# Three convolutions of a batch made into one of seven taps, in a four-stage network kernel

## What was changed

C2, C3 and C4 of a batch become one convolution of seven taps (slot `Y`, once for each super), whose 32 by 32 weights are made on the chip for each batch. `WA` multiplies the weights of layer 3 with those of layer 4 (scaled by style on GpSimd, slot `WV`) into five taps, VectorE scales them into `wp`, `WB` multiplies them with those of layer 2 into seven, and ScalarE copies them to `wm`. The two positions at each end of a row are still computed layer by layer in small matmuls (`EA`, `EB`, `EC`), with small VectorE operations between them; `XE` on GpSimd copies the end columns of `x2`. `const_tensor` and `const_vector` make the combined bias. The slots stand at other places in the four steps. Before the loop one super is done whole, where the kernel before did C1 twice, C2 and C3 twice and C4 once; the load of `x` comes after the loads for the preparation, ScalarE prepares before it handles the attention weights, and the table of coefficients is made for the first stage alone, the other three after step 1. The diff, cut; the removed bodies of C2, C3 and C4 stand in the kernel above.

```diff
...
+EXPERTS_PE = ("1", "B2", "B1", "B3", "2", "WL", "BB")
+SIGNS_PE = ("1", "B3", "B1", "B4", "2", "B5", "B2")
+EVEN_LATENT = (("1", "NF.0", "NF.1") + parts("Q0", 0, 3) + ("V3", "Q0.3") + parts("O3", 0, 15) + ("S0",)
+               + parts("O3", 15, 24) + ("2",) + parts("Q1", 0, 3) + ("V0", "Q1.3") + parts("O0", 0, 15)
                + ("S1",) + parts("O0", 15, 24))
...
+ODD_LATENT = (("1",) + parts("Q2", 0, 3) + ("V1", "Q2.3") + parts("O1", 0, 9) + ("2",)
               + parts("O1", 9, 15) + ("S2",) + parts("O1", 15, 24))
 NEXT_LATENT = (parts("Q3", 0, 3) + ("V2", "Q3.3", "NN.0") + parts("O2", 0, 15) + ("S3", "NN.1")
                + parts("O2", 15, 24))
...
 PE_ORDER = {
...
+    ATTN: (QK_ATTN + ("C1",) + pv_attn() + ("WA", "EA"),
+           QK_ATTN + ("WB", "EB") + pv_attn("CT", "EC"),
+           QK_ATTN + ("Y.0",) + pv_attn() + ("Y.1", "Y.2"),
+           QK_ATTN + pv_attn("CT")),
+    EXPERTS: (fill(EXPERTS_PE, ("C1",), ("WA", "EA")), fill(EXPERTS_PE, ("WB", "EB"), ("CT", "EC")),
+              fill(EXPERTS_PE, ("Y.0",), ("Y.1",)), fill(EXPERTS_PE, ("Y.2",), ("CT",))),
+    LATENT: (fill(EVEN_LATENT, ("C1",), ("WA", "EA")),
+             fill(ODD_LATENT, ("WB", "EB"), ("CT", "EC")) + NEXT_LATENT,
+             fill(EVEN_LATENT, (), ("Y.0", "Y.1", "Y.2")),
+             fill(ODD_LATENT, (), ("CT",)) + NEXT_LATENT),
+    SIGNS: (fill(SIGNS_PE, ("C1",), ("WA", "EA")), fill(SIGNS_PE, ("WB", "EB"), ("CT", "EC")),
+            fill(SIGNS_PE, ("Y.0",), ("Y.1",)), fill(SIGNS_PE, ("Y.2",), ("CT",))),
 }
...
-FIRST = (("C1", 0), ("C2", 0), ("C3", 0), ("C2", 1), ("C4", 0), ("C3", 1), ("CT", 0), ("CU", 0),
-         ("C1", 1))
+CONST_STEPS = (5, 9)
...
+    if slot == "WA":
+        pe.wait_ge(k.wv_ready, u + 1)
+        pe.wait_ge(k.x2_ready, 4 * u + 4)
+        for tap, first, lo, hi in ((-1, 0, 0, 3), (0, 1, 1, 4), (1, 0, 1, 4), (2, 1, 2, 5)):
+            for half in h:
                 for q in range(4):
                     rows = slice(q * S, (q + 1) * S)
...
+                    out = k.pc[half * 64:(half + 1) * 64, q, 0:10 * S].rearrange(
+                        "p (b d o) -> p b d o", b=2, d=5)
+                    mm = nc.tensor.matmul(
+                        out[:, :, lo:hi, :],
+                        k.ct3[rows, (TAPS + 1) * c + tap + 1:(TAPS + 1) * c + tap + 3, :].rearrange("p a o -> p (a o)"),
+                        k.wv[rows, 2 * half:2 * half + 2, first:first + 5:2, :],
+                        start=tap == -1, stop=True, skip_group_check=True)
+        mm.then_inc(k.wa_done, 1)
+    if slot == "WB":
+        pe.wait_ge(k.wp_ready, 2 * u + 2)
+        pe.wait_ge(k.xe_steps, 4 * u + 1)
+        for shift in range(TAPS):
+            for half in h:
+                for q in range(4):
                     rows = slice(half * 64, (half + 1) * 64)
...
+                    out = k.pc[q * S:(q + 1) * S, half, 0:2 * NEAR * S].rearrange(
+                        "p (b d o) -> p b d o", b=2, d=NEAR)
+                    mm = nc.tensor.matmul(out[:, :, 2 - shift:7 - shift, :],
+                                          k.cu2[rows, c, shift, :], k.wp[rows, q, :, :, :],
+                                          start=shift == 0, stop=True, skip_group_check=True)
+        mm.then_inc(k.wb_done, 1)
+    if slot == "EA":
+        pe.wait_ge(k.x2e_ready, 2 * u + 2)
+        for shift in range(TAPS):
+            for half in h:
+                for q in range(4):
+                    rows = slice(q * S, (q + 1) * S)
+                    mm = nc.tensor.matmul(
+                        k.pc[half * 64:(half + 1) * 64, q, 10 * S:10 * S + 16],
+                        k.cw2[rows, c, 2 * shift:2 * shift + 2, :].rearrange("p a o -> p (a o)"),
+                        k.x2e[rows, 2 * half:2 * half + 2, :, 2 - shift:6 - shift],
+                        start=shift == 0, stop=shift == TAPS - 1)
+        mm.then_inc(k.ea_done, 1)
+    if slot == "EB":
+        pe.wait_ge(k.xe_steps, 4 * u + 4)
+        for half in h:
+            rows = slice(half * 64, (half + 1) * 64)
+            nc.tensor.matmul(k.pc[rows, 2, 0:48],
+                             k.cw3[rows, c, 0:2, :].rearrange("p a o -> p (a o)"),
+                             k.x3e[rows, :, :, 1:4], start=True, stop=False, skip_group_check=True)
+        for half in h:
+            for src, dst, at in ((1, 0, 0), (0, 1, 2)):
+                rows = slice(half * 64 + src * S, half * 64 + (src + 1) * S)
+                mm = nc.tensor.matmul(k.pc[half * 64 + dst * S:half * 64 + (dst + 1) * S, 2, 0:48],
+                                      k.cw3[rows, c, 2, :], k.x3e[rows, :, :, at:at + 3],
+                                      start=False, stop=True, skip_group_check=True)
+        mm.then_inc(k.eb_done, 1)
+    if slot == "EC":
+        pe.wait_ge(k.ye_steps, 2 * u + 2)
+        pe.wait_ge(k.wm_ready, 2 * u + 2)
+        for shift in range(TAPS):
             for b in range(GB):
...
+                half, bb = divmod(b, 2)
+                rows = slice(half * 64, (half + 1) * 64)
+                for q, g, count in ((0, 0, 4),) if bb == 0 else ((0, 2, 2), (2, 0, 2)):
+                    mm = nc.tensor.matmul(
+                        k.pc[b * S:(b + 1) * S, 0, 4 * g:4 * (g + count)], k.cw4[rows, c, shift, :],
+                        k.y3e[rows, 2 * q + bb:2 * (q + count):2, :, shift:shift + 2],
+                        start=shift == 0 and q == 0, stop=shift == TAPS - 1, skip_group_check=True)
+        mm.then_inc(k.ec_done, 1)
+    if slot == "Y":
+        if part == 0:
+            pe.wait_ge(k.wm_ready, 2 * u + 2)
+            pe.wait_ge(k.x2_ready, 4 * u + 4)
+            pe.wait_ge(k.ec_steps, 3 * u + 1)
+            pe.wait_ge(k.yT_low, 4 * u)
+        for near in ((0, 1), (2, 3), (4, 5, 6))[part]:
+            for g in range(4):
+                for b in range(GB):
+                    q = quadrant2(b, g)
+                    rows = slice(q * S, (q + 1) * S)
+                    at = EDGE + near
+                    mm = nc.tensor.matmul(k.pc[b * S:(b + 1) * S, g, EDGE:D - EDGE],
+                                          k.wm[rows, b, near, :], k.x2[rows, b, at:at + IN],
+                                          start=near == 0, stop=near == NEAR - 1)
+        if part == 2:
+            mm.then_inc(k.conv_done, 1)
...
+    if slot == "WB":
+        act.wait_ge(k.wb_done, u + 1)
+        act.wait_ge(k.conv_done, u)
+        for half in range(2):
+            nc.scalar.copy(k.wm[:, 2 * half:2 * half + 2, :, :].rearrange("p b d o -> p (b d o)"),
+                           k.pc[:, half, 0:2 * NEAR * S]).then_inc(k.wm_ready, 1)
+    if slot == "Y":
+        act.wait_ge(k.conv_done, u + 1)
+        act.wait_ge(k.y_turned, 4 * u)
+        for g in range(banks):
+            empty(k.y[:, g, EDGE:D - EDGE], k.pc[:, g, EDGE:D - EDGE], (T_A4, T_K), c, 4 * s + g,
+                  k.y_ready)
...
+    if slot == "WA":
+        dve.wait_ge(k.wa_done, u + 1)
+        dve.wait_ge(k.ea_done, u + 1)
+        dve.wait_ge(k.y_turned, max(4 * u - 2, 0))
+        scale = k.table[:, c, T_A2 + 8 * s:T_A2 + 8 * (s + 1)].rearrange("p (q b) -> p q b", b=2)
+        for q in (0, 2):
+            nc.vector.tensor_tensor(
+                k.wp[:, q:q + 2, :, :, :].rearrange("p q b d o -> p q b (d o)"),
+                k.pc[:, q:q + 2, 0:10 * S].rearrange("p q (b n) -> p q b n", b=2),
+                scale[:, q:q + 2, :].unsqueeze(3).broadcast_to([P, 2, 2, 5 * S]), ALU.mult
+                ).then_inc(k.wp_ready, 1)
+    if slot == "EA":
+        at = 4 * u
+        x3e = k.x3e[:, :, :, :].rearrange("p n e j -> p n (e j)")
+        a2 = k.table[:, c, T_A2 + 8 * s:T_A2 + 8 * (s + 1)]
+        b2 = k.table[:, c, T_B2 + 8 * s:T_B2 + 8 * (s + 1)]
+        dve.wait_ge(k.ea_done, u + 1)
+        dve.wait_ge(k.eb_done, u)
+        nc.vector.tensor_tensor(
+            x3e[:, :, 1:9].rearrange("p (q b) m -> p q b m", b=2),
+            k.pc[:, :, 10 * S:10 * S + 16].rearrange("p q (b m) -> p q b m", b=2),
+            a2.rearrange("p (q b) -> p q b", b=2).unsqueeze(3).broadcast_to([P, 4, 2, 8]), ALU.mult
+            ).then_inc(k.xe_steps, 1)
+        dve.wait_ge(k.xe_steps, at + 1)
+        nc.vector.tensor_tensor(x3e[:, :, 1:9], x3e[:, :, 1:9],
+                                b2.unsqueeze(2).broadcast_to([P, 8, 8]), ALU.add
+                                ).then_inc(k.xe_steps, 1)
+        dve.wait_ge(k.xe_steps, at + 2)
+        for m, col in enumerate((1, 8)):
+            nc.vector.scalar_tensor_tensor(out=x3e[:, :, col], in0=b2, scalar=k.ends[:, m:m + 1],
+                                           in1=x3e[:, :, col], op0=ALU.mult, op1=ALU.add
+                                           ).then_inc(k.xe_steps, 1)
+    if slot == "EB":
+        y3e = k.y3e[:, :, :, :].rearrange("p n e j -> p n (e j)")[:, :, 1:7]
+        dve.wait_ge(k.eb_done, u + 1)
+        dve.wait_ge(k.ec_done, u)
+        nc.vector.tensor_tensor(
+            y3e, k.pc[:, 2, 0:48].rearrange("p (n m) -> p n m", n=8),
```

(171 more changed lines are left out.)

551 lines of the change are left out of this document (244 added, 307 removed).

## The program it belongs to

```python
TYPES = ('same', 'upsample', 'same', 'downsample')
def _layer(x, style, w, b, mw, mb, typ):            # K = 3 taps, 32 channels in and out
    s = style @ mw.T + mb
    weight = SCALE * w * s[:, None, :, None]
    demod = lax.rsqrt(jnp.sum(weight * weight, axis=(2, 3)) + EPS)
    weight = weight * demod[:, :, None, None]
    if typ == 'same':
        out = jax.vmap(_conv_same)(x, weight) + b[None, :, None]
    elif typ == 'upsample':                         # stride 2 transposed, then blur [1,3,3,1]/4
        out = jax.vmap(_conv_up)(x, weight.transpose(0, 2, 1, 3)) + b[None, :, None]
        out = _blur(out, 2.0 * blur_k, (1, 1))
    elif typ == 'downsample':                       # blur [1,3,3,1]/8, then stride 2
        xb = _blur(x, blur_k, (2, 2))
        out = jax.vmap(_conv_down)(xb, weight) + b[None, :, None]
    return out
out = x
for i, typ in enumerate(TYPES):
    out = _layer(out, style, weights[i], biases[i], mod_w[i], mod_b[i], typ)
```

## Where the time went without the edit

| what | value |
|---|---|
| time, median of 3 runs | 2720.58 us (2719.03 to 2728.35) |
| the profiled execution's own time, and its span | 2724.42 us, 2722.2 us |
| TensorE matmul busy | 2551.0 us (94% of the span), 45600 instructions |
| TensorE weight load busy (overlaps) | 1740.5 us (64%), 45600 |
| VectorE busy | 1686.7 us (62%), 3202 |
| ScalarE busy | 912.5 us (34%), 1805 |
| GpSimd busy | 126.4 us (5%), 177 |
| chain that ended last, by engine | PE 88%, DVE 6%, issue 4%, ACT 1% |

### Its profile

One profiled execution on the slowest core, in us unless ns is written; L12 is line 12 of the kernel. 1 busy time (PEld: TensorE's weight loads), 2 busy tenths in 40 slices (PEclk: granted clock), 3 DMA queues, 4 the chain that ended last, 5 costly groups with the idle time before them and its releaser, 6 DMA issues.

```text
span 2722.2 us, 99201 instructions
## 1 busy us (share of the span) xinstructions
PE 2551.0 (94%) x45600; PEld 1740.5 (64%) x45600; DVE 1686.7 (62%) x3202; ACT 912.5 (34%) x1805; POOL 126.4 (5%) x177
## 2 busy tenths in 40 slices
PE   3899999999989999989999999999999999999998
PEld 1556656666655555557777777777777777556565
DVE  5556666666655555556777777777777777544443
ACT  2333333323323333333333333333333333344443
POOL 0000000000001101100000000000000000000000
PEclk9999999999999999999999999999999999999999
DMA  3021011101114334321122222222222222121211
GB/s 118 34 70 42 27 42 42 42 27 42 42 43 141 107 126 138 102 86 56 68 94 76 95 79 95 79 95 79 94 79 95 79 93 89 65 76 58 79 40 54
DMA packets 104637, 203.36 MB, mean 75 GB/s; under 512 B 8224, under 2 KB 11808, under 8 KB 103968
## 3 DMA queue, kind: packets, MB, share of 16 engines
q1 hardware_dynamic: 104224, 197.03, 21.5%
HBM read 159.26 MB, written 37.75 MB: 72 GB/s over the span
## 4 chain that ended last, share of the span: by engine, by line
PE 88%; DVE 6%; issue 4%; ACT 1%; DMA 0%; SPq 0%; POOL 0%; DVEq 0%; ACTq 0%
PE ps L493 13%; PE ps L1478 13%; PE ps L1424 10%; PE ps L813 7%; PE ps L307 7%; PE ps L355 7%; PE ps L328 4%; PE ps L289 4%; PE ps L824 4%; PE ps L1438 4%; PE ps L841 3%; PE ps L862 3%; PE ps L339 3%; PE ps L369 2%; PE ps L1463 1%
## 5 line engine op out<-in xcount | busy, mean ns | idle before, releaser
L1424 PEld LDWEIGHTS ps<-qaT,wq 128*128 128x128 f32 x2560 | 310.7, 189 | 64.4 <-issue 54.1
L1424 PE MATMUL ps<-qaT,wq 128*128 128x256 f32 x2560 | 335.7, 285 | 6.4 <-DVE qf L1584 4.5
L1478 PE MATMUL ps<-wvo,oT 128*128 128x512 f32 x1024 | 268.1, 402 | 0.9 <-DVE oT L1593 0.9
L383 ACT ACTIVATE y<-ps,table 128x512 f32<-128x512 f32 x241 | 175.5, 778 | 271.7 <-PE ps L355 188.6
L383 ACT ACTIVATE x<-ps,table 128x512 f32<-128x512 f32 x242 | 172.5, 776 | 186.5 <-PE ps L307 94.5
L307 PE MATMUL ps<-x,cw 32*64 32x512 f32 x3072 | 193.8, 619 | 26.6 <-issue 22.8
L1478 PEld LDWEIGHTS ps<-wvo,oT 128*128 128x128 f32 x1024 | 188.3, 189 | 44.6 <-issue 9.5
L813 PE MATMUL ps<-wqkv_parts,yTs 128*128 128x512 f32 x768 | 200.0, 411 | 12.1 <-DVE ctxh L954 11.8
L355 PE MATMUL ps<-y,cw 64*32 64x512 f32 x3072 | 189.3, 604 | 7.0 <-issue 3.9
L813 PEld LDWEIGHTS ps<-wqkv_parts,yTs 128*128 128x128 f32 x768 | 144.0, 194 | 63.2 <-issue 33.2
L1570 ACT ACTIVATE scores<-scores,rms 128x256 f32<-128x256 f32 x128 | 58.1, 500 | 367.5 <-DVE scores L1612 367.3
(11 more groups left out here) (191 smaller groups left out, 3806.9 us busy)
## 6 DMA issues: line engine op xcount, KB each, us to landing
wvo_low<-wvo_low SPq DMA_DIRECT2D x64, 1024.0 KB, 5.7
x_after<-xres SPq DMA_DIRECT2D x96, 256.0 KB, 4.9
xin<-x_after SPq DMA_DIRECT2D x24, 1024.0 KB, 5.8
xres<-x_after SPq DMA_DIRECT2D x96, 256.0 KB, 2.6
xin<-x SPq DMA_DIRECT2D x8, 1024.0 KB, 5.6
xres<-x SPq DMA_DIRECT2D x32, 256.0 KB, 2.6
latent_stage<-w_o SPq DMA_DIRECT2D x8, 1024.0 KB, 5.5
out<-xres SPq DMA_DIRECT2D x32, 256.0 KB, 2.0
```

Source lines behind the costliest of these rows:

```text
L383: nc.scalar.activation(out, k.pc[:, bank, :], ACT.Identity, bias=bias, scale=scale).then_inc(ready, 1)
L1424: mm = nc.tensor.matmul(k.pb[:, 2 + kind, j * T2:(j + 1) * T2], lhsT, rhs, start=m == 0, stop=m == len(factors) - 1)
L1478: mm = nc.tensor.matmul(k.pb[:, g, :], l.oT[:, int(kind == 1), g, hp, :], l.wvl[:, hp, :] if kind == 2 else l.wvo[:, 4 * c + hp, :], start ...
```

## Forecast, written ahead of the run

The prediction took TensorE to bound the kernel: 2720 us, less 160 for convolution work and 10 at the begin, plus 35 for bared waits, gave 2585 us, range 2515 to 2650; faster was given 0.94.

## Measured

Run time stayed within half a per cent, up by 0.26%.

The changed kernel takes 2731.1 us (median of 20 runs, 2721.3 to 2742.41), the kernel before 2722.84 us beside it: a ratio of 1.0026 with a 95% interval of 1.0014 to 1.0038, so it is 0.3% slower. The forecast was 2585 us. The profiled execution has a span of 2730.2 us against 2722.2.

The account below looks back on a forecast made before the run.

Parts of the forecast that it names:

- TensorE's 94%: Whole kernel: TensorE is busy for 94% of the span, so what leaves it should leave the time.
- The allowance of 35 us: Steps without filler: uneven convolution work lays bare waits for VectorE, 35 us given back.
- no convolution waits long for anything: TensorE's convolutions in the kernel before: no group of them waits long for anything; no size given.
- The work that went: TensorE: 583.7 us of C2, C3, C4 replaced by 424 us, so about 160 us given up.
- Seven taps: Y on TensorE: 7168 instructions of 32 by 32 with 508 columns at 36.9 ns each, 265 us.
- the two weight products: WA and WB on TensorE: 2048 and 1536 instructions, about 59 us and about 60 us.
- the ends: Small matmuls of the ends on TensorE: 3072 at 10.4 ns, 32 us, with 40 us allowed.
- The ends' chain: EA, VectorE, EB, VectorE, EC stops TensorE over 5 us in each of 32 supers: 2730 us; slower given 0.03.
- The begin: Begin: ScalarE no longer stands behind the 13.46 us transfer of attention weights; 10 us gain, with one super done whole.

## Looking back

### Why the prediction was wrong

**The cause.** The prediction read TensorE's 94% as "TensorE bounds the kernel" and let every microsecond that leaves TensorE leave the time. In attention, 735 us of the 2722, that is false. With two of the three taps of C2 left out of the kernel before and all orders kept, experts, latent attention and signs fell by 21 to 25 us each for about 32 us of work less, and attention did not fall (743.4 us against 735.0, one run each). Steps of attention that did C2 with no time at half clock were as long with 2 us less of TensorE in them (22.2 us against 22.1). A step there goes at the pace of the block's own exchange between TensorE, VectorE and ScalarE, as far as the waits tell, and the old convolutions were filler that stood in its waits in every step. The change took filler out of those waits and piled the rest up elsewhere, and attention went from 735.0 to 804.1 us, which ate what the begin (21.7 us), experts (12.1) and signs (27.8) gained.

**How it lost time, not only failed to gain.** In attention the new matmuls hold TensorE for 30.5 us less than the old convolutions (132.9 us against 163.4). All other matmuls of the stage take 52.7 us longer (526.0 to 578.7; about 3.6 us of that is one C1 more inside the stage), and TensorE is idle for 46.6 us more: waits for VectorE went from 20.8 to 50.5 us, "issue" pauses from 31.2 to 48.0. The first of these two losses goes with the clock granted to TensorE, which stood at half for 54 us of the stage before and for 185 after.

Adding matmuls that nobody reads, 33.9 us of them, into the empty place of the fourth step cost nothing: the stage took 796.0 us in one run, against 804.1. TensorE's busy time grew by only 10.7 us, and half clock fell to 131 us. The Trainium skill says in "TensorE: Matmul & The Clock Gate", Part 1, that the gate sets the clock by how busy the engine has recently been; in the fourth step the run with added work agrees, with 1.2 us at half clock a step against 6.5. Moving three taps of Y, and ScalarE's step behind them, from the end of the third step into that place, with no work added or removed, made the stage 23.3 us shorter and the kernel 2708.3 us, 0.75% faster than the kernel before.

**Two sizes from the traces.** Take the last 27 steps of attention in all eight traces, each against the mean of its kernel and its place among the four: a least-squares fit over these 216 steps gives 0.33 us of step for each us at half clock and 0.97 us for each us of "issue" pause. With the four steps before them the same fit gives 0.44 and 1.58, so the second size is loose. Between whole runs of one kernel, with the time at half clock worked out from span and granted clock, a us at half clock goes with 0.35 us of time (twenty runs of the changed kernel) and 0.50 (nine of the kernel before). By these, 131 us more at half clock are worth 43 to 66 us; 17 us more of pauses are worth about as much as they last, or somewhat more. These are fits, and no run changed one of the two alone.

**The allowance of 35 us.** The prediction named this very thing, uneven filler that lays bare waits for VectorE, as a cost of 35 us. TensorE's idle time outside the begin grew by 94 us: 46.6 in attention, 28.7 in latent attention, 18.3 in experts. Its reading that no convolution waits long for anything also passed over the row of C2, 26.6 us of waits with 22.8 of "issue" pauses. The sum did not have the lower clock at all: the matmuls that the change left alone kept TensorE busy for 59 us more (1995.3 to 2054.6 us), 52.7 of them in attention.

**The work that went.** 160 us were forecast, 130 us were measured, by the time in which at least one of the matmuls runs. Seven taps at 273 us (265 forecast) and the two weight products at 59 and 64 us (59 and 60) were priced well; the ends measured 62.7 us instead of 40. Their price was taken from matmuls of 32 by 32 that fill the array (10.4 ns each), and the ends pay 16.5 ns (EA, 25.3 us over 1536), 17.4 ns (EC, 20.0 over 1152) and 45 ns (EB, 17.4 over 384). With these the time adds up: 130 us less of convolution, 59 us more of other matmuls and 77 us more of idle time (94 less the begin's 17) make 6 us more, against 8.0 between the two spans; the other 2 us lie in how far the two kinds of matmuls overlap.

**The ends' chain** was the strongest fear of the prediction: that going from TensorE to VectorE and back for the ends stops TensorE for 5 us in each of 32 supers, which eats the gain and leaves 2730 us. The time came out there by luck. All waits of TensorE for VectorE's operations on the ends come to 19.6 us in the whole kernel, 8.0 of them in the begin, and none of them in attention. Leaving three of EA's four VectorE operations out in attention gave 6.7 us of 804, which one run cannot tell from nothing; they are not the main cause.

**The begin** gained 21.7 us where 10 were forecast, though part of that is work now done later: one super stands ahead of the loop, where C1 stood there twice.

**Latent attention and experts** lost gain to waits as well. In latent attention TensorE's busy time fell by 28 us and its idle time rose from 41 to 69, with waits for VectorE from 29.9 to 59.5 us. Two taps of added filler in its empty places (37 us) cost 19.8 us, so about half of a microsecond of convolution counts there in those places. That the lost gain is the waits left without filler is supported by this and not settled. In experts TensorE had 30 us less to do and the stage fell by 12.1. Before C1 and before the first taps of Y it waits 27.0 us for the VectorE operation on the turned result (L508), which has to empty a PSUM bank that they write (columns: us, times, longest):

```profile
...
PE ps L364 <- DVE yTs L508: 13.9, 8, 3.1
PE ps L277 <- DVE yTs L508: 13.1, 8, 2.3
...
```

In the kernel before, all waits for VectorE in this stage come to 6.6 us, after to 37.9. No run changed the order there, so why that operation comes late is open.

**What stays open.** After the move of Y, attention still took 780.8 us against 735.0. Most of that is the first step of four (27.3 against 22.8 us), which has convolution work in its middle and at its end. TensorE stands at half clock there for 7.9 us a step, where it was 1.0, and has 3.2 us of "issue" pauses, where it had 1.7. Filling the fourth step left the 7.9 us at 7.0 and the move of Y left them at 9.4, so this half clock does not come from the empty fourth step; its cause is open. Cutting 64 instructions from C1 in its middle (2.4 us) or from WA and EA at its end (1.4 us) gave 1.4 and 1.7 us, which does not separate the place of the work from its number of instructions. No run made the block's own chain over VectorE shorter, so that this chain sets the pace of a step is read from waits.

### What to carry to other kernels

A busy share near 100% says what bounds a stage only if steps with less of that work are shorter: compare steps of one stage that differ in filler, or take some work out and look, before an engine's saved time is counted as saved. Work that fills the waits of another chain should be spread over them; here, taking it away cost more than it gave, as attention went from 735.0 to 804.1 us and its time at half clock from 54 to 185. Price small matmuls from rows of their own shape and number side by side where there are any: the smallest row in the trace gave 10.4 ns, and the new ones paid 16.5 to 45. When busy times are added over rows, look whether the rows overlap: two rows of EC add up to 37.4 us, and its line was busy for 20.0.

### What was not expected of the hardware

TensorE's "issue" pauses are not scattered. In the order of TensorE's own instructions (matmuls, weight loads, semaphore instructions), all 42 of them over 0.3 us in attention of the changed kernel, and all 30 in that of the kernel before, stand at the same place of a block of 256 (position 193 or 194, counted from the program's first). They last up to 2.8 us after and 3.5 us before, and most stand within the densest runs of small matmuls: 16,384 of about 10 to 12 ns each are in this stage. The Trainium skill, in "Runtime: NRT & Kernel Launch", section "Instruction fetch mechanics", says that instructions are fetched in blocks of 256 and that crossing a block is mostly hidden. The period agrees; here it was not hidden, with 46.2 us of such pauses in one stage. That the pauses are these fetches no run here shows.

A stage that was given more matmuls did not get longer: 33.9 us more of them, 796.0 us against 804.1, with 131 us at half clock against 185.
